# Router and shared expert of a perceiver block: the order of gated products, expert picks and down groups

## Chip, core and metric

The kernel runs as one program on one core of a Trainium2 chip. The metric is the device time of one execution in microseconds (us); the time before is the median of three runs.

## What is computed

The block is a cross attention, a self attention and a mixture of experts, each added to the residual stream of 1024 tokens of width 512. Only the mixture is touched. With `flat_x` the normalised tokens:

```python
logits = flat_x @ gate_w.T
scores = softmax(logits).T                     # 16 experts x 1024 tokens
topk_weight, topk_idx = top_k(scores, 128)     # each expert picks 128 tokens
xg = flat_x[topk_idx]
h  = gelu(xg @ Wg.T) * (xg @ Wu.T)             # per expert, 512 -> 2048
eo = (h @ Wd.T) * topk_weight                  # 2048 -> 512, scattered back by addition
shared = (gelu(flat_x @ Sg.T) * (flat_x @ Su.T)) @ Sd.T   # 512 -> 1024 -> 512, all tokens
x = x + scattered + shared
```

## The kernel before, in words

Every fp32 product is made of three fp32r products: each operand is split into a high part (a ScalarE copy) and a low part (VectorE or GpSimd subtracts the high part), and lines 43 to 45 issue low times high, high times low, high times high.

The shared expert's first half (`hidden`, line 1269) has 8 blocks `c` of 128 hidden columns. In a block there are two halves of 512 tokens; a half is 12 products of the gate weights and 12 of the up weights, into PSUM banks 0 and 1 (half 0) or 2 and 3 (half 1). ScalarE takes the gelu of the gate bank (line 1405), and VectorE multiplies it with the up bank into `c_hs` (`gated`, line 1540). So a bank is free again when the gated product of that half is done (semaphore `hs_ready`). GpSimd splits the weights of the block after next (`c_sgul` line 1670, then `c_sdl` line 1672).

The 16 rounds of `pick` (line 1542) stand in the same VectorE queue. Each finds the 8 largest scores of every expert: MAX8, FIND_INDEX8, a small COPY and CAST, MATCH_REPLACE8. Before, rounds 0 and 1 follow the products of block 0; then a loop (line 1571) runs round 2c, product (c, 0), round 2c+1, product (c, 1) for c = 1 to 7. TensorE waits ahead of block c for both products of block c-1 (line 1311).

After block 7 TensorE turns the picked weights and tokens (lines 1314, 1315). The second half of the shared expert then runs in 8 down groups of 128 tokens (line 1318): ScalarE copies `c_hsh` (line 1434), VectorE subtracts `c_hsl` (line 1580), TensorE makes 24 products, and VectorE adds them to the residual (`c_y`, line 1587, semaphore `y_ready`). SyncE stores `y`.

Behind the last add, TensorE turns the gathered rows of expert 0 (`turn_rows`, line 1331), ScalarE and VectorE split them (lines 1448, 1619), and the 16 experts follow. An expert has 4 steps `n`; a step needs a gate, an up and a down tile of 1 MB, split by ScalarE (line 1455) and VectorE (line 1615). The tiles of steps 0 and 1 of expert 0 are loaded early (SyncE, line 1217), those of steps 2 and 3 lie where the shared down weights are, so their loads stand behind the last store of `y`. TensorE's order of expert 0 is gate 0, up 0, gate 1, turn of hidden 0 (line 1349), up 1, gate 2, down 0, turn of hidden 1, `turn_rows` of expert 1, up 2, and so on.

Of the kernel before, what the change touches and what calls it, by code (L numbers as in the profile page):

```python
# [8 lines left out]
ALU = mybir.AluOpType  # L9
ACT = mybir.ActivationFunctionType  # L10
# [63 lines left out]
def steps(engine, count, step):  # L74

    step(0)
    with engine.Fori(1, count) as i:
        step(i)
# [1051 lines left out]
def mixture(nc, ps, gate, sg, su, sd, wg, wu, wd, xn_dram, out, x, ident, stats, xth, xtl, x_at, free):  # L1130
# [49 lines left out]
    assert sb.offset <= SBUF_END, sb.offset  # L1180

    with semaphores(nc, "c_") as sem:
        gate_in, s_in, sd_in = sem("gate_in"), sem("s_in"), sem("sd_in")
# [19 lines left out]
        with nc.Block() as block:  # L1203
# [64 lines left out]
            def _(pe):  # L1268
                def hidden(c, par):

                    pe.wait_ge(sgu_lo, c + 1)
                    for half in range(2):
                        at = slice(half * 512, (half + 1) * 512)
                        for a, s in ((0, sg_ps), (1, su_ps)):
                            for k in range(KD):
                                mm = products(pe, ps[:, 2 * half + a, :], (sguh[:, par, a, k, :], sgul[:, par, a, k, :]), (xth[:, k, at], xtl[:, k, at]), k == 0, k == KD - 1)
                            mm.then_inc(s, 1)
# [27 lines left out]
                mm.then_inc(turn_ps, 1)  # L1305
                pe.wait_ge(hs_ready, 2)
                hidden(1, 1)
                with pe.Fori(1, KI // 2) as cc:
                    for par in range(2):
                        c = cc * 2 + par  # L1310
                        pe.wait_ge(hs_ready, c * 2)
                        hidden(c, par)
                pe.wait_ge(removed, C // 8)
                pe.transpose(ps[:, 5, 0:E], best[:, :], ident[0:E, 0:E])
                pe.transpose(ps[:, 5, E:2 * E], best_at[:, :], ident[0:E, 0:E]).then_inc(picked_ps, 1)
                pe.wait_ge(sd_lo, KI)

                def step(gg):
                    for h_ in range(2):
                        g = gg * 2 + h_  # L1320
                        pe.wait_ge(hs_lo, g + 1)
                        if not isinstance(gg, int):
                            pe.wait_ge(y_ready, g - 1)
                        for k in range(KI):
                            mm = products(pe, ps[:, 6 + h_, :], (hsh[h_][:, k, :], hsl[h_][:, k, :]), (sdh[:, k, :], sdl[:, k, :]), k == 0, k == KI - 1)
                        mm.then_inc(down_ps, 1)

                steps(pe, G // 2, step)
                pe.wait_ge(y_ready, G)

                def turn_rows(e):
                    pe.wait_ge(gathered, (e + 1) * 16)
                    for k in range(KD):
                        mm = pe.transpose(ps[:, 6, k * P:(k + 1) * P], xg[:, k * P:(k + 1) * P], ident[:, :])  # L1334
                    mm.then_inc(xgt_ps, 1)
# [26 lines left out]
                def expert(e, par, first, last):  # L1362

                    pe.wait_ge(xgt_ready, e + 1)
                    for n in range(NI):
# [11 lines left out]
                        times_rows(e, par, n, 1)  # L1377

                turn_rows(0)
                expert(0, 0, True, False)  # L1380
                with pe.Fori(0, E // 2 - 1) as ee:
# [8 lines left out]
            def _(act):  # L1390
                def split_shared(c, par):
# [6 lines left out]
                    act.activation(sdh[:, at, :].rearrange("p a n -> p (a n)"), sd_raw[:, :], ACT.Copy).then_inc(sd_hi, 1)  # L1398

                def gelu_shared(c):  # L1400
                    for half in range(2):
                        act.wait_ge(sg_ps, 2 * c + half + 1)
                        if not isinstance(c, int) or c:
                            act.wait_ge(hs_ready, 2 * c + half - 1)
                        act.activation(gelu_s[:, half, :], ps[:, 2 * half, :], ACT.Gelu).then_inc(s_gelu, 1)

# [14 lines left out]
                with act.Fori(1, KI // 2) as cc:  # L1421
# [3 lines left out]
                    gelu_shared(cc * 2)  # L1425
                gelu_shared(KI - 1)
                act.wait_ge(hs_ready, 2 * KI)

                def step(gg):
                    for h_ in range(2):  # L1430
                        g = gg * 2 + h_
                        if not isinstance(gg, int):
                            act.wait_ge(down_ps, g - 1)
                        act.activation(hsh[h_][:, :, :], hs[:, :, bass.ds(g * P, P)], ACT.Copy).then_inc(hs_hi, 1)

                steps(act, G // 2, step)

# [6 lines left out]
                def turned_rows(e, par):  # L1444
                    act.wait_ge(xgt_ps, e + 1)
                    if not isinstance(e, int) or e >= 2:
                        act.wait_ge(u_ps, (e - 1) * NI)
                    act.activation(xgth[:, par], ps[:, 6, :].rearrange("p (k n) -> p k n", k=KD), ACT.Copy).then_inc(xgt_hi, 1)

# [13 lines left out]
                def expert(e, par, first, last):  # L1463
                    for n in range(NI):
                        if not (last and n == NI - 1):
                            for a in range(2):
                                split_weights(*((e, n + 1) if n < NI - 1 else (e + 1, 0)), a)
                        gelu_expert(e, n)
                        split_weights(e, n, 2)
                        if n:  # L1470
                            turned_hidden(e, n - 1)
                        elif not first:
                            turned_hidden(e - 1, NI - 1)
                        if n == 2 and not last:
                            turned_rows(e + 1, 1 - par)

                act.wait_ge(su_ps, 2 * KI)
                for a in range(2):
                    split_weights(0, 0, a)
                act.wait_ge(y_ready, G)  # L1480
                turned_rows(0, 0)
                expert(0, 0, True, False)
# [7 lines left out]
            def _(dve):  # L1490
# [73 lines left out]

                def pick_and_gate(c):
                    pick(c * 2)
                    gated(c, 0)
                    pick(c * 2 + 1)
                    gated(c, 1)

                with dve.Fori(1, KI) as c:
                    pick_and_gate(c)
                dve.wait_ge(picked_ps, 1)
                dve.tensor_copy(weight[:, :], ps[:, 5, 0:E]).then_inc(token_ready, 1)
                dve.tensor_copy(token[:, :], ps[:, 5, E:2 * E]).then_inc(token_ready, 1)
                def split_shared_hidden(gg, h_):
                    g = gg * 2 + h_
                    at = slice(g * P, g * P + P) if isinstance(g, int) else bass.ds(g * P, P)
                    dve.wait_ge(hs_hi, g + 1)
                    dve.tensor_tensor(hsl[h_][:, :, :], hs[:, :, at], hsh[h_][:, :, :].bitcast(F32), ALU.subtract).then_inc(hs_lo, 1)  # L1580

                def add_shared(gg, h_, more):
                    g = gg * 2 + h_
                    at = slice(g, g + 1) if isinstance(g, int) else bass.ds(g, 1)
                    dve.wait_ge(y_out[h_], gg * 16)
                    dve.wait_ge(down_ps, g + 1)
                    dve.tensor_tensor(y[:, h_, :], x[:, at, :].rearrange("p a n -> p (a n)"), ps[:, 6 + h_, :], ALU.add).then_inc(y_ready, 1)
                    if more:
                        split_shared_hidden(gg + 1, h_)

                split_shared_hidden(0, 0)
                split_shared_hidden(0, 1)

                def step(gg):
                    for h_ in range(2):
                        add_shared(gg, h_, True)
                steps(dve, G // 2 - 1, step)
                for h_ in range(2):
                    add_shared(G // 2 - 1, h_, False)

# [16 lines left out]
                def turned_rows(e, par):  # L1617
                    dve.wait_ge(xgt_hi, e + 1)
                    dve.tensor_tensor(xgtl[:, par], ps[:, 6, :].rearrange("p (k n) -> p k n", k=KD), xgth[:, par].bitcast(F32), ALU.subtract).then_inc(xgt_ready, 1)  # L1619

# [6 lines left out]
                def expert(e, par, first, last):  # L1627
                    for n in range(NI):
# [10 lines left out]
                        if not (last and n == NI - 1):  # L1639
                            for a in range(2):  # L1640
                                split_weights(*((e, n + 1) if n < NI - 1 else (e + 1, 0)), a)
# [6 lines left out]

                for a in range(2):
                    split_weights(0, 0, a)  # L1650
                turned_rows(0, 0)
                dve.wait_ge(token_ready, 2)
                dve.wait_ge(y_ready, G)
# [124 lines left out]
```

## Time and profile before

| | |
|---|---|
| median of 3 runs | 1430.77 us (1427.66 to 1437.45) |
| profiled execution | 1429.68 us |
| its span, first to last instruction | 1427.9 us |
| TensorE busy (matmul) | 1315.3 us, 92% |
| VectorE busy | 1022.8 us, 72% |
| ScalarE busy | 749.7 us, 53% |
| GpSimd busy | 322.1 us, 23% |

The times in the rows below are microseconds from the first instruction of the span. The router and the shared expert run from about 656 to 844, the experts from there to the end. "Idle before" in brackets is the time in which the engine stood still ahead of an instruction, with what ended it.

### The profile page before, as it was taken

To read this page: it belongs to the slowest core of one execution; us is meant where nothing else is said; L and a number is where in the kernel's file an instruction comes from. 1 tells how busy PE (TensorE), PEld (TensorE's weight loads), DVE (VectorE), ACT (ScalarE), POOL (GpSimd) and SP (SyncE) were. 2 spreads that over 40 slices of the span, in tenths; PEclk is the share of its full clock that TensorE was granted. 3 is DMA by queue.
4 is the path that set the end of the run, shared out by engine and by line. 5 is a ranking of instruction groups with operands and counts; after the bars stand their busy time and mean duration, and the time that the engine had idled before them with its cause. 6 is when DMAs were issued, how large, how long until landed. Compare 5 with 4: busy or idle time off the path is not lost.

```text
span 1427.9 us, 22048 instructions
## 1 busy us (share of the span) xinstructions
PE 1315.3 (92%) x7914; PEld 1115.1 (78%) x7914; DVE 1022.8 (72%) x1387; ACT 749.7 (53%) x932; POOL 322.1 (23%) x206
## 2 busy tenths in 40 slices
PE   5899999997699999796889989999999999999997
PEld 4789999996688888684567768888888888888885
DVE  6466777663346656634578449999999999999994
ACT  3455555552233443412211138777777777777772
POOL 0233333331102121101322011222222222222212
PEclk9799999999599999896989999999999999999999
DMA  7233333320211101003511039999999999999971
GB/s 235 84 90 91 89 89 89 89 67 1 52 30 57 32 29 59 30 0 107 221 41 44 30 153 420 384 369 365 378 364 382 369 364 379 360 375 377 375 277 40
DMA packets 79692, 263.77 MB, mean 185 GB/s; under 512 B 6888, under 2 KB 43144, under 8 KB 54920
## 3 DMA queue, kind: packets, MB, share of 16 engines
q1 hardware_dynamic: 76072, 254.90, 48.5%
q0 software_dynamic: 3584, 8.39, 2.5%
q8 instruction: 23, 0.38, 0.1%
q14 instruction: 13, 0.11, 0.0%
HBM read 254.68 MB, written 8.59 MB: 184 GB/s over the span
## 4 chain that ended last, share of the span: by engine, by line
PE 49%; DVE 2%; issue 2%; ACT 1%; DMA 0%; POOLq 0%; DVEq 0%; SPq 0%; ACTq 0%; POOL 0%
PE ps L43 15%; PE ps L45 15%; PE ps L44 15%; PE ps L1349 2%; DVE c_slots_lo L1615 1%; PE ps L1334 0%; DVE c_best_at L1549 0%; DVE c_hs L1540 0%; PE ps L1286 0%; DMA c_sd_raw<-in_sd 0%; DVE c_xn L1504 0%; ACT all_xth L1416 0%; DVE c_htl L1610 0%; ACT c_wdh L1455 0%; POOLq L1203 0%
## 5 line engine op out<-in xcount | busy, mean ns | idle before, releaser
L1615 DVE TENSOR_TENSOR c_slots_lo<-c_slots,c_weh 128x2048 fp32r<-128x2048 f32 x128 | 287.3, 2286 | 9.2 <-ACT c_weh L1455 9.2
L1455 ACT ACTIVATE c_weh<-c_slots 128x2048 fp32r<-128x2048 f32 x128 | 237.5, 1907 | 0.0
L43 PE MATMUL ps<-c_weh,c_xgtl 128*128 128x512 f32 x512 | 206.6, 403 | 4.3 <-DVE c_xgtl L1619 4.3
L45 PE MATMUL ps<-c_weh,c_xgth 128*128 128x512 f32 x512 | 200.6, 392 | 0.0
L44 PE MATMUL ps<-c_slots_lo,c_xgth 128*128 128x512 f32 x512 | 200.3, 391 | 0.0
L1455 ACT ACTIVATE c_wdh<-c_slots 128x2048 fp32r<-128x2048 f32 x64 | 122.9, 1920 | 136.6 <-PE ps L45 136.6
L1615 DVE TENSOR_TENSOR c_slots_lo<-c_slots,c_wdh 128x2048 fp32r<-128x2048 f32 x64 | 146.1, 2283 | 0.0
L43 PEld LDWEIGHTS ps<-c_weh,c_xgtl 128*128 128x128 f32 x512 | 96.8, 189 | 22.6 <-DVE c_xgtl L1619 4.6
L45 PEld LDWEIGHTS ps<-c_weh,c_xgth 128*128 128x128 f32 x512 | 96.6, 189 | 21.2
L44 PEld LDWEIGHTS ps<-c_slots_lo,c_xgth 128*128 128x128 f32 x512 | 97.0, 189 | 18.4
L1697 POOL TENSOR_TENSOR c_pool_stand<-ident 128x1 f32<-128x1 f32 x16 | 31.8, 1984 | 351.2 <-DVE c_eo L1625 351.2
L43 PE MATMUL ps<-c_wdh,c_htl 128*128 128x512 f32 x256 | 101.6, 397 | 1.7 <-DVE c_htl L1610 1.7
L45 PE MATMUL ps<-c_wdh,c_hth 128*128 128x512 f32 x256 | 101.4, 396 | 0.0
L44 PE MATMUL ps<-c_slots_lo,c_hth 128*128 128x512 f32 x256 | 101.2, 395 | 0.0
L715 POOL TENSOR_TENSOR cTl<-ctxT_raw,cTh 128x771 fp32r<-128x771 f32 x32 | 55.3, 1727 | 151.7 <-ACT cTh L401 151.7
L43 PE MATMUL ps<-pth,cl 128*128 128x256 f32 x192 | 58.0, 302 | 21.8 <-DVE p L600 17.6
L719 POOL TENSOR_TENSOR cl<-ctx_raw,ch 128x768 fp32r<-128x768 f32 x32 | 59.5, 1860 | 67.4 <-ACT ch L405 67.4
L411 ACT ACTIVATE prob<-prob,neg_max 128x257 f32<-128x257 f32 x64 | 32.1, 503 | 77.8 <-DVE neg_max L544 77.8
L995 DVE TENSOR_TENSOR b_qkl<-ps,b_qkh 128x512 fp32r<-128x512 f32 x32 | 22.1, 691 | 62.8 <-ACT b_qkh L917 62.3
L43 PE MATMUL ps<-all_xth,c_sgul 128*128 128x512 f32 x128 | 51.8, 405 | 15.6 <-DVE c_hs L1540 15.6
L43 PEld LDWEIGHTS ps<-c_wdh,c_htl 128*128 128x128 f32 x256 | 48.1, 188 | 13.7 <-DVE c_htl L1610 2.8
L43 PEld LDWEIGHTS ps<-pth,cl 128*128 128x128 f32 x192 | 38.1, 198 | 25.6 <-issue 24.8
(258 smaller groups left out, 3516.3 us busy)
## 6 DMA issues: line engine op xcount, KB each, us to landing
c_slots<-in_wg SPq DMA_DIRECT2D x64, 1024.0 KB, 6.8
c_slots<-in_wu SPq DMA_DIRECT2D x64, 1024.0 KB, 7.1
c_slots<-in_wd SPq DMA_DIRECT2D x64, 1024.0 KB, 6.7
ctxT_raw<-in_ctxT SPq DMA_DIRECT2D x32, 385.5 KB, 3.3
ctx_raw<-in_ctx SPq DMA_DIRECT2D x32, 384.0 KB, 3.2
b_wqk_raw<-in_attn_wq SPq DMA_DIRECT2D x10, 256.0 KB, 3.0
b_wqk_raw<-in_attn_wk SPq DMA_DIRECT2D x10, 256.0 KB, 3.3
b_wv_raw<-in_attn_wv SPq DMA_DIRECT2D x9, 256.0 KB, 4.1
```

The lines of the kernel that those rows point to most:

```text
L43: pe.matmul(out, wl, xh, start=start, stop=False)
L44: pe.matmul(out, wh, xl, start=False, stop=False)
L45: return pe.matmul(out, wh, xh, start=False, stop=stop)
L411: mm = act.activation(row, row, ACT.Exp, bias=neg_max[:, b % 2, s:s + 1], accum_out=sums[:, b % 2, s:s + 1])
L715: pool.tensor_tensor(cTl[:, b % 2, :, 0:J], ctxT_raw[:, b % 2], cTh[:, b % 2, :, 0:J].bitcast(F32), ALU.subtract).then_inc(ctxT_lo, 1)
L719: pool.tensor_tensor(cl[:, b % 2, :, :], ctx_raw[:, b % 2], ch[:, b % 2, :, :].bitcast(F32), ALU.subtract).then_inc(ctx_lo, 1)
L995: dve.tensor_tensor(qkl[:, a, at], ps[:, (6, 4)[a] + half, :], qkh[:, a, at].bitcast(F32), ALU.subtract).then_inc(qk_lo, 1)
L1349: mm = pe.transpose(ps[:, 4, k * P:(k + 1) * P], h[:, n % 2, k * P:(k + 1) * P], ident[:, :])
L1455: act.activation(hi, slots[n][:, a], ACT.Copy).then_inc(we_hi[a], 1)
L1615: dve.tensor_tensor(slots_lo[n][:, a], slots[n][:, a], hi.bitcast(F32), ALU.subtract).then_inc(we_lo[a], 1)
L1697: pool.tensor_tensor(pool_stand[:, :], ident[:, 0:1], ident[:, 0:1], ALU.mult)
```

## The change

- VectorE: product (c, half) stands ahead of picking round 2c+half, no longer behind it; in block 7 the splits of down groups 0 and 1 stand behind the products of their halves and ahead of rounds 14 and 15.
- TensorE: the wait for products of the block before is taken per half (`hs_ready` of 2c-1 ahead of half 0, 2c ahead of half 1).
- ScalarE: the high parts of down groups 0 and 1 are copied between the two gelus of block 7, since these groups need half 0 alone.
- TensorE: down group 0 goes ahead of the wait for the last picking round and of the turn of the picked tokens; the other groups follow.
- Expert 0: the gate and up tiles of steps 0 and 1 are split within down groups 0 to 3 by ScalarE and VectorE; the gathered rows are turned ahead of down group 7, into bank 4 in place of bank 6, and split there. TensorE waits for no `y_ready` ahead of expert 0; ScalarE and VectorE still do, as the experts' buffers lie over the residual.

The loads of the tiles of steps 2 and 3 keep their place behind the last store of `y`.

```diff
# TensorE
 def hidden(c, par):
     pe.wait_ge(sgu_lo, c + 1)
     for half in range(2):
+        if not (isinstance(c, int) and c == 0):
+            pe.wait_ge(hs_ready, 2 * c - 1 + half)
...
-    pe.wait_ge(hs_ready, 2)
     hidden(1, 1)
...
-            pe.wait_ge(hs_ready, c * 2)
...
+    pe.wait_ge(sd_lo, KI)
+    shared_down(0)
     pe.wait_ge(removed, C // 8)
     pe.transpose(ps[:, 5, 0:E], best[:, :], ident[0:E, 0:E])
     pe.transpose(ps[:, 5, E:2 * E], best_at[:, :], ident[0:E, 0:E]).then_inc(picked_ps, 1)
+    for g in range(1, G - 1):
+        shared_down(g)
-    steps(pe, G // 2, step)
-    pe.wait_ge(y_ready, G)
     turn_rows(0)
+    shared_down(G - 1)
     expert(0, 0, True, False)
# ScalarE
-    gelu_shared(KI - 1)
-    act.wait_ge(hs_ready, 2 * KI)
+    gelu_half(KI - 1, 0)
+    split_shared_hidden(0)
+    split_shared_hidden(1)
+    gelu_half(KI - 1, 1)
...
     act.wait_ge(su_ps, 2 * KI)
-    for a in range(2):
-        split_weights(0, 0, a)
+    for n in range(2):
+        for a in range(2):
+            split_weights(0, n, a)
+            split_shared_hidden(2 + 2 * n + a)
+    split_shared_hidden(G - 2)
+    split_shared_hidden(G - 1)
+    turned_rows(0, 0)
     act.wait_ge(y_ready, G)
-    turned_rows(0, 0)
# VectorE
-    pick(c * 2)
-    gated(c, 0)
-    pick(c * 2 + 1)
-    gated(c, 1)
+    with dve.Fori(1, KI - 1) as c:
+        for half in range(2):
+            gated(c, half)
+            pick(c * 2 + half)
+    gated(KI - 1, 0)
+    split_shared_hidden(0)
+    pick(C // 8 - 2)
+    gated(KI - 1, 1)
+    split_shared_hidden(1)
+    pick(C // 8 - 1)
...
+    for n in range(2):
+        for a in range(2):
+            g = 2 * n + a
+            add_shared(g)
+            split_shared_hidden(g + 2)
+            if g == 0:
+                dve.wait_ge(picked_ps, 1)
+                dve.tensor_copy(weight[:, :], ps[:, 5, 0:E]).then_inc(token_ready, 1)
+                dve.tensor_copy(token[:, :], ps[:, 5, E:2 * E]).then_inc(token_ready, 1)
+            split_weights(0, n, a)
+    for g in (4, 5):
+        add_shared(g)
+        split_shared_hidden(g + 2)
+    add_shared(G - 2)
     turned_rows(0, 0)
+    add_shared(G - 1)
```

## Rows read from the trace of the kernel before

**Rows 1.** Windows: busy us (instructions) of each engine, then TensorE's granted clock, DMA.
```profile
core 0: us, PE busy (x) PEld busy (x) DVE busy (x) ACT busy (x) POOL busy (x), PEclk, DMA share, GB/s
758.20:770.40 12.20, 11.16 (x49) 8.92 (x49) 10.35 (x23) 2.77 (x6) 3.65 (x2) 1.00 0.22 64
797.20:801.00 3.80, 3.79 (x9) 3.03 (x10) 1.00 (x1) 0.00 (x0) 0.18 (x1) 0.50 0.25 69
1140.00:1176.00 36.00, 36.00 (x169) 29.63 (x168) 33.99 (x23) 27.19 (x23) 8.09 (x6) 1.00 0.98 368
```

**Rows 2.** Timeline of TensorE: start, duration, line, out<-in, count, idle before.
```profile
719.00 0.79 PE L43 MATMUL ps<-all_xth,c_sgul 128*128 128x512 f32 x1 [10.44 <-DVE c_hs L1540]
733.77 0.49 PE L43 MATMUL ps<-all_xth,c_sgul 128*128 128x512 f32 x1 [1.04 <-DVE c_hs L1540]
...
797.21 0.77 PE L43 MATMUL ps<-c_sdh,c_hsl 128*128 128x512 f32 x1 [3.23 <-DVE c_hsl L1580]
844.58 0.66 PE L1334 MATMUL ps<-ident,c_xg 128*128 128x128 f32 x4 [0.85 <-DVE c_y L1587]
849.59 0.80 PE L43 MATMUL ps<-c_weh,c_xgtl 128*128 128x512 f32 x1 [4.35 <-DVE c_xgtl L1619]
...
866.36 0.50 PE L43 MATMUL ps<-c_wdh,c_htl 128*128 128x512 f32 x1 [0.25 <-DVE c_htl L1610]
...
869.70 0.60 PE L1334 MATMUL ps<-ident,c_xg 128*128 128x128 f32 x4
```

**Rows 3.** Timeline of VectorE in blocks 1, 2 and 4.
```profile
707.80 1.21 DVE L1546 MAX8 c_best<-c_score 16x8 f32<-16x1024 f32 x1
...
710.48 1.61 DVE L1551 COPY c_best<-c_best 16x8 f32 x1
712.01 0.15 DVE L1552 CAST c_best_at<-c_best_at 16x8 uint32 x1
...
713.41 0.67 DVE L1540 TENSOR_TENSOR c_hs<-c_gelu_s,ps 128x512 f32 x1
714.01 1.21 DVE L1546 MAX8 c_best<-c_score 16x8 f32<-16x1024 f32 x1
...
718.20 0.67 DVE L1540 TENSOR_TENSOR c_hs<-c_gelu_s,ps 128x512 f32 x1
...
748.56 1.22 DVE L1552 CAST c_best_at<-c_best_at 16x8 uint32 x1
```

**Rows 4.** Timeline of GpSimd in the same blocks.
```profile
709.73 2.34 POOL L1670 TENSOR_TENSOR c_sgul<-c_s_raw,c_sguh 128x1024 fp32r<-128x1024 f32 x1 [7.54 <-ACT c_sguh L1396]
712.03 1.27 POOL L1672 TENSOR_TENSOR c_sdl<-c_sd_raw,c_sdh 128x512 f32 x1
...
746.11 2.40 POOL L1670 TENSOR_TENSOR c_sgul<-c_s_raw,c_sguh 128x1024 fp32r<-128x1024 f32 x1 [8.56 <-ACT c_sguh L1396]
748.46 1.30 POOL L1672 TENSOR_TENSOR c_sdl<-c_sd_raw,c_sdh 128x512 f32 x1
```

**Rows 5.** Timeline of VectorE from the last product to the last add.
```profile
793.97 0.69 DVE L1540 TENSOR_TENSOR c_hs<-c_gelu_s,ps 128x512 f32 x1 [0.57 <-PE ps L45]
...
795.78 2.42 DVE L1580 TENSOR_TENSOR c_hsl<-c_hs,c_hsh 128x1024 fp32r<-128x1024 f32 x2 [0.96 <-ACT c_hsh L1434]
...
838.40 0.69 DVE L1587 TENSOR_TENSOR c_y<-x,ps 128x512 f32<-128x512 f32 x1 [2.98 <-PE ps L45]
...
843.84 0.69 DVE L1587 TENSOR_TENSOR c_y<-x,ps 128x512 f32<-128x512 f32 x1 [4.75 <-PE ps L45]
```

**Rows 6.** The page's costliest groups: the two halves of a weight tile's split.
```profile
L1615 DVE TENSOR_TENSOR c_slots_lo<-c_slots,c_weh 128x2048 fp32r<-128x2048 f32 x128 | 287.3, 2286 | 9.2 <-ACT c_weh L1455 9.2
L1455 ACT ACTIVATE c_weh<-c_slots 128x2048 fp32r<-128x2048 f32 x128 | 237.5, 1907 | 0.0
```

**Rows 7.** Timeline of SyncE's queue: the first load of step 2 of expert 0.
```profile
845.24 0.35 SPq L1217 DMA_DIRECT2D c_slots<-in_wg  x1
```

**Rows 8.** DMA issues from 845.1 to 845.7: that load and the next; us to landing.
```profile
c_slots<-in_wg SPq DMA_DIRECT2D x1, 1024.0 KB, 4.9
c_slots<-in_wu SPq DMA_DIRECT2D x1, 1024.0 KB, 7.0
```

More of the change, by code:

```diff
@@ L1180, in mixture, with rows_bank @@
     assert sb.offset <= SBUF_END, sb.offset
+    def rows_bank(e):
+        return 4 if isinstance(e, int) and e == 0 else 6
     with semaphores(nc, "c_") as sem:
@@ L1309, in _, with shared_down @@
                     for par in range(2):
-                        c = cc * 2 + par
-                        pe.wait_ge(hs_ready, c * 2)
[L1312 to L1326, printed above, removed]
-                steps(pe, G // 2, step)
-                pe.wait_ge(y_ready, G)
+                        hidden(cc * 2 + par, par)
+                def shared_down(g):
+                    pe.wait_ge(hs_lo, g + 1)
+                    if g >= 2:
+                        pe.wait_ge(y_ready, g - 1)
+                    for k in range(KI):
+                        mm = products(pe, ps[:, 6 + g % 2, :], (hsh[g % 2][:, k, :], hsl[g % 2][:, k, :]), (sdh[:, k, :], sdl[:, k, :]), k == 0, k == KI - 1)
+                    mm.then_inc(down_ps, 1)
                 def turn_rows(e):
@@ L1333, in turn_rows @@
                     for k in range(KD):
-                        mm = pe.transpose(ps[:, 6, k * P:(k + 1) * P], xg[:, k * P:(k + 1) * P], ident[:, :])
+                        mm = pe.transpose(ps[:, rows_bank(e), k * P:(k + 1) * P], xg[:, k * P:(k + 1) * P], ident[:, :])
                     mm.then_inc(xgt_ps, 1)
@@ L1377, in expert @@
                         times_rows(e, par, n, 1)
+                pe.wait_ge(sd_lo, KI)
+                shared_down(0)
+                pe.wait_ge(removed, C // 8)
+                pe.transpose(ps[:, 5, 0:E], best[:, :], ident[0:E, 0:E])
+                pe.transpose(ps[:, 5, E:2 * E], best_at[:, :], ident[0:E, 0:E]).then_inc(picked_ps, 1)
+                for g in range(1, G - 1):
+                    shared_down(g)
                 turn_rows(0)
+                shared_down(G - 1)
                 expert(0, 0, True, False)
@@ L1398, in split_shared, with gelu_half, split_shared_hidden @@
                     act.activation(sdh[:, at, :].rearrange("p a n -> p (a n)"), sd_raw[:, :], ACT.Copy).then_inc(sd_hi, 1)
-                def gelu_shared(c):
[L1401 to L1405, printed above, removed]
+                def gelu_half(c, half):
+                    act.wait_ge(sg_ps, 2 * c + half + 1)
+                    if not isinstance(c, int) or c:
+                        act.wait_ge(hs_ready, 2 * c + half - 1)
+                    act.activation(gelu_s[:, half, :], ps[:, 2 * half, :], ACT.Gelu).then_inc(s_gelu, 1)
+                def gelu_shared(c):
+                    gelu_half(c, 0)
+                    gelu_half(c, 1)
+                def split_shared_hidden(g):
+                    if g >= 2:
+                        act.wait_ge(down_ps, g - 1)
+                    else:
+                        act.wait_ge(hs_ready, 2 * KI - 1)
+                    if g == G // 2:
+                        act.wait_ge(hs_ready, 2 * KI)
+                    act.activation(hsh[g % 2][:, :, :], hs[:, :, g * P:(g + 1) * P], ACT.Copy).then_inc(hs_hi, 1)
                 act.wait_ge(var_done, 1)
@@ L1425, in _ @@
                     gelu_shared(cc * 2)
-                gelu_shared(KI - 1)
-                act.wait_ge(hs_ready, 2 * KI)
[L1429 to L1436, printed above, removed]
+                gelu_half(KI - 1, 0)
+                split_shared_hidden(0)
+                split_shared_hidden(1)
+                gelu_half(KI - 1, 1)
                 def gelu_expert(e, n):
@@ L1447, in turned_rows @@
                         act.wait_ge(u_ps, (e - 1) * NI)
-                    act.activation(xgth[:, par], ps[:, 6, :].rearrange("p (k n) -> p k n", k=KD), ACT.Copy).then_inc(xgt_hi, 1)
+                    if isinstance(e, int) and e == 0:
+                        act.wait_ge(hs_lo, G)
+                    act.activation(xgth[:, par], ps[:, rows_bank(e), :].rearrange("p (k n) -> p k n", k=KD), ACT.Copy).then_inc(xgt_hi, 1)
                 def split_weights(e, n, a):
@@ L1465, in expert @@
                         if not (last and n == NI - 1):
-                            for a in range(2):
+                            for a in range(0 if first and n == 0 else 2):
                                 split_weights(*((e, n + 1) if n < NI - 1 else (e + 1, 0)), a)
@@ L1477, in _ @@
                 act.wait_ge(su_ps, 2 * KI)
-                for a in range(2):
-                    split_weights(0, 0, a)
+                for n in range(2):
[5 more added lines that the diff above has]
+                turned_rows(0, 0)
                 act.wait_ge(y_ready, G)
-                turned_rows(0, 0)
                 expert(0, 0, True, False)
@@ L1563, in _ @@
                 pick(1)
-                def pick_and_gate(c):
-                    pick(c * 2)
-                    gated(c, 0)
-                    pick(c * 2 + 1)
-                    gated(c, 1)
[L1571 to L1575, printed above, removed]
@@ L1576, in split_shared_hidden @@
-                def split_shared_hidden(gg, h_):
-                    g = gg * 2 + h_
-                    at = slice(g * P, g * P + P) if isinstance(g, int) else bass.ds(g * P, P)
-                    dve.wait_ge(hs_hi, g + 1)
[L1580 to L1585, printed above, removed]
-                    dve.wait_ge(down_ps, g + 1)
-                    dve.tensor_tensor(y[:, h_, :], x[:, at, :].rearrange("p a n -> p (a n)"), ps[:, 6 + h_, :], ALU.add).then_inc(y_ready, 1)
-                    if more:
-                        split_shared_hidden(gg + 1, h_)
@@ L1591, in _, with split_shared_hidden @@
[L1591 to L1599, printed above, removed]
+                def split_shared_hidden(g):
+                    dve.wait_ge(hs_hi, g + 1)
+                    dve.tensor_tensor(hsl[g % 2][:, :, :], hs[:, :, g * P:(g + 1) * P], hsh[g % 2][:, :, :].bitcast(F32), ALU.subtract).then_inc(hs_lo, 1)
@@ new lines, in add_shared @@
+                def add_shared(g):
+                    if g >= 2:
+                        dve.wait_ge(y_out[g % 2], g // 2 * 16)
+                    dve.wait_ge(down_ps, g + 1)
+                    dve.tensor_tensor(y[:, g % 2, :], x[:, g, :], ps[:, 6 + g % 2, :], ALU.add).then_inc(y_ready, 1)
+                with dve.Fori(1, KI - 1) as c:
[3 more added lines that the diff above has]
+                gated(KI - 1, 0)
@@ L1618, in turned_rows @@
                     dve.wait_ge(xgt_hi, e + 1)
-                    dve.tensor_tensor(xgtl[:, par], ps[:, 6, :].rearrange("p (k n) -> p k n", k=KD), xgth[:, par].bitcast(F32), ALU.subtract).then_inc(xgt_ready, 1)
+                    dve.tensor_tensor(xgtl[:, par], ps[:, rows_bank(e), :].rearrange("p (k n) -> p k n", k=KD), xgth[:, par].bitcast(F32), ALU.subtract).then_inc(xgt_ready, 1)
                 def weigh(e):
@@ L1639, in expert @@
                         if not (last and n == NI - 1):
-                            for a in range(2):
+                            for a in range(0 if first and n == 0 else 2):
                                 split_weights(*((e, n + 1) if n < NI - 1 else (e + 1, 0)), a)
@@ L1647, in expert @@
                             turned_rows(e + 1, 1 - par)
-                for a in range(2):
-                    split_weights(0, 0, a)
+                for n in range(2):
[12 more added lines that the diff above has]
+                add_shared(G - 2)
                 turned_rows(0, 0)
+                add_shared(G - 1)
                 dve.wait_ge(token_ready, 2)
```

## The prediction

> **What bounds the kernel now.** I read the windows by stage first, then TensorE's timeline for its idle time, then the queues of VectorE and GpSimd beside it. From the first turn of expert 1 on, TensorE is the bound: 36.00 of 36 us busy at full clock, VectorE 33.99 [rows 1]. So what TensorE reaches earlier there moves the end one for one, as long as the weights keep up. Ahead of it, TensorE waits on VectorE in five places [rows 2]: 10.44 us ahead of block 2; 1.04 ahead of block 3, and the same row stands ahead of blocks 4 to 7, five in all; 3.23 ahead of down group 0; 4.35 ahead of expert 0, behind its row turn at 844.58; and 0.25 ahead of its first down product. Idle time costs a second time: after 3.23 us of it the granted clock is 0.50, the 1.2 GHz level, and 9 products take 3.80 us [rows 1]; the slow first products at 719.00 and 849.59 (0.79, 0.80) look the same, those after 1.04 (0.49) don't [rows 2]. The scale is a group of 24 products at full clock: 5.44 us, from two adds (843.84 less 838.40) [rows 5]. A half block is as long, a block 10.88; its period was 12.20 [rows 1].
>
> VectorE is nearly as full in the blocks: 10.35 of 12.20 [rows 1]. A product takes 0.60 of its queue (713.41 to 714.01), a round 4.19 (714.01 to 718.20) [rows 3]. Two of each make 9.58, under TensorE's 10.88. But the small copies of a round collide with GpSimd: the copy at 710.48 took 1.61 and ended with GpSimd's split of 709.73, the cast at 748.56 took 1.22 beside the split of 748.46 [rows 3, 4]. A cast without that takes 0.15 [rows 3].
>
> **The blocks.** Product (1, 0) can now start where round 2 started, 707.80, round 2 at 708.40, its copy at 711.08 (2.68 behind, as 710.48 to 707.80). GpSimd holds it until 712.05 (709.73 + 2.34) as before, so product (1, 1) starts at 713.41 as before. TensorE, which waits for the product of the same half of the block before, is released at once for block 2, half 0, and 0.80 after 713.41 for half 1 (718.20 to 719.00 is that handover) [rows 2, 3]: the 10.44 goes.
>
> What is late next is VectorE, because it starts behind. Let product (c, 1) start at s. Round 2c+1 starts at s+0.60, product (c+1, 0) at s+4.79, round 2c+2 at s+5.39, its copy at s+8.07. TensorE's half (c+1, 1) runs from s+0.80. GpSimd's split began 12.34 after a block's start (733.77 to 746.11) [rows 2, 4], so 6.8 after its second half's, s+7.65, and holds that copy to s+10.05. The round loses 2.0, and the next s is 2 × (0.60 + 4.19) + 2.0 = 11.58 later. TensorE would need 10.88, so it waits some 0.7 per block, short idles like the 1.04 that left the clock alone. This binds at blocks 2 to 5; no weights are left to split beside round 12. So s is 713.41, then four times 11.58: 759.73 for block 5, then 9.58: 769.31 for block 6, and product (7, 0) starts 4.79 later, 774.10.
>
> At this place the Trainium skill (SBUF — State Buffer, Who interferes with whom) has a rule that speaks against the change: whichever of VectorE's two-port copy and a GpSimd instruction starts first keeps the shared port for the whole instruction. By that rule the cast behind the held copy could also lose to the second split, 1.27 to 1.30 long; at 712.01 the cast got through though that split started at 712.03 [rows 3, 4], so I add nothing; by the rule at its worst four blocks lose 1.3 more, 5.2 us.
>
> **Down group 0 and the last rounds.** From product (7, 0) to the first down product it was 3.24 (793.97 to 797.21) [rows 2, 5], so group 0 starts at 777.34. TensorE ends block 7 at about 777.0 (half (6, 1) from 760.5, then three halves), so nothing is lost, where 3.23 and its clock were. Group 0 ends at 782.8. VectorE meanwhile: the low part of group 0 starts 1.81 behind the product (793.97 to 795.78) and takes 1.21 (half of 2.42) [rows 5], to 777.12; round 14 to 781.31; product (7, 1) to 781.91; low part of group 1 to 783.12; round 15 to 787.31. TensorE's queue has the wait for that last round ahead of groups 1 to 7, so it idles from 782.8 to about 787.8 (0.5 for the two small turns and the handover). That is a new wait of 5.0, longer than the 3.23, so the clock falls. The loss then was 797.21 to 843.84 less 8 × 5.44 = 3.1 [rows 2, 5]; I take 3.0.
>
> Groups 1 to 6 are 32.64, the row turn 0.45, group 7 5.44: the last add starts at 787.8 + 38.5 + 3.0 = 829.3, where it was 843.84: **14.5 earlier**.
>
> The moved splits hide: per group VectorE has add 0.69, low part 1.21, one tile 2.29 = 4.2, and ScalarE (copy 1.91 and one high part) less than that, of 5.44 [rows 5, 6]. Uncovered, the four tiles are 9.2 on VectorE. The gather has six groups to land in, the split of its rows group 7. SyncE's order stays.
>
> **Expert 0.** Time runs from the last add, t = 0. TensorE goes on at once: no 0.85, no 4.35, no slow clock. Step 2 is next: its first load issued at 1.4 (845.24) landed 4.9 later, the second, a quarter to half us behind, took 7.0 [rows 7, 8]: 6.3 and about 8.8. ScalarE takes 1.91 for each, VectorE 2.29 [rows 6]: low parts at 10.5 and 13.0, then the down tile 15.3, then the hidden's low part 0.69: 16.0. TensorE gets to that point after five groups of 2.72 and a turn of 0.44: 14.0. It waits 2.1, then one group and a turn: expert 1's row turn at 16.1 + 2.72 + 0.44 = 19.3. Before: 869.70 less 843.84 = 25.9 [rows 2, 5]. **6.6 earlier**. Whether 2.1 us of idle lowers the clock lies between 1.04 (no) and 3.23 (yes): 0 to 3.1; 1.04 is nearer, so I take 0. Later loads come every 2.5 us or so, and three feed a step of 8.7, so they gain on TensorE.
>
> The added waits are two register waits per block on TensorE; an expert's steps have more of them, and TensorE is busy without a break there [rows 1]: at most 0.1 each, under VectorE's bound.
>
> **Sum.** 14.5 + 6.6 = 21.1 off the profiled execution of 1429.68: 1408.6. The median of the runs is 1.1 above that execution; so 1409.7, rounded to **1410**.
>
> **Rivals.**
> - *Rounds free of GpSimd* (0.14): the copies fall beside the splits. For: a round's copy at s+2.7 meets none. Against: product times lock the phases. Then TensorE bounds the blocks, half (7, 0) ends near 768.6, the last round at 768.7 + 13.2 = 781.9, 5.4 earlier: 1404; with no clock drop 1401.
> - *GpSimd holds the casts too, or the clock falls in expert 0* (0.17): 5.2 or 3 more: 1413 to 1418.
> - *Expert 0 gains nothing* (0.08): the loads, still behind the last store, are what its end hangs on. For: step 2 waits on them by my own count. Against: only 2.1 of 8.7 us. 1409.7 + 6.6 = 1416.
> - *Slower* (0.05): the waits per half block break TensorE's stream so often that the granted clock falls to 0.50 through the blocks. A drop costs about 2.4 (11 or 12 products at 0.43 in place of 0.23); thirteen half blocks make 31: 1441; it decides from nine drops. Against: five idles of 1.04 left the clock at 1.00 [rows 1, 2].
> - *The rounds are not off TensorE's path*: they are not, by my own sum; the last round sets 787.8. This is in the forecast.
>
> **Chances.** Forecast (1405 to 1414) 0.56, the rivals 0.14, 0.17, 0.08 and 0.05. Range for 8 in 10: 1402 to 1419, from the first rival's 1401 to 1404 up to the second's 1418. A measurement can tell about 1% (14.3 us, 1416.5) from no change: faster than that 0.84 (forecast, first rival, most of the second), within 1% 0.11 (third and the rest of the second), slower 0.05.
>
> **What would show it.** Right: no idle of 10 us ahead of block 2; a block period near 11.6 with one copy of a round some 2 us long per block; down group 0 at about 777; TensorE idle near 5 us behind it until the last MATCH_REPLACE8, at 787; last add near 829; no wait ahead of expert 0 and one of about 2 us ahead of its first down product. Wrong: periods of 10.9 (then GpSimd held no copy); drops of the clock within blocks; idle on c_slots_lo in experts 0 and 1 (then the loads bind); a wait of a down group on c_hsl (then the moved splits don't hide).

## The result, and the profile after

The changed kernel takes 1404.68 us (median) against 1429.22 in the same runs, a ratio of 0.984 with a 95% interval of 0.981 to 0.987: by the ratio 23 us faster (19 to 27), where 21.1 off, 1410, was forecast. The median is that of three executions (1404.33 to 1411.46); a fourth took 2182.43 at a granted clock of 0.555, a slow state, and is left out of every comparison (with it the median would be 1408.07). The profiled execution took 1404.68, span 1402.9.

The earlier stages shift from one execution to the next, so the stage is best counted from its own start, the copy of the scores out of PSUM (697.44 before, 696.05 after):

| us behind the copy of the scores | before | forecast | after |
|---|---|---|---|
| product (1, 1) starts | 20.8 | 15.97 | 15.78 |
| block period | 12.20 | 11.58 | 11.36 |
| product (7, 0) starts | 91.1 | 76.7 | 75.6 |
| first down product | 99.8 | 79.9 | 78.8 |
| end of the last round | 96.0 | 89.9 | 88.5 |
| last add starts | 146.4 | 131.9 | 129.3 |
| from there to expert 1's row turn | 25.9 | 19.3 | 19.3 |

TensorE's timeline after (start, duration, line, out<-in, count, idle before), all its waits over 0.1 us from block 2 to expert 1's row turn, and that turn:

```profile
712.55 0.50 PE L43 MATMUL ps<-all_xth,c_sgul 128*128 128x512 f32 x1 [0.19 <-DVE c_hs L1553]
723.91 0.50 PE L43 MATMUL ps<-all_xth,c_sgul 128*128 128x512 f32 x1 [0.18 <-DVE c_hs L1553]
735.27 0.50 PE L43 MATMUL ps<-all_xth,c_sgul 128*128 128x512 f32 x1 [0.19 <-DVE c_hs L1553]
746.65 0.50 PE L43 MATMUL ps<-all_xth,c_sgul 128*128 128x512 f32 x1 [0.19 <-DVE c_hs L1553]
758.01 0.50 PE L43 MATMUL ps<-all_xth,c_sgul 128*128 128x512 f32 x1 [0.19 <-DVE c_hs L1553]
...
774.83 0.47 PE L43 MATMUL ps<-c_sdh,c_hsl 128*128 128x512 f32 x1 [0.20 <-DVE c_hsl L1580]
...
784.56 0.23 PE L1375 MATMUL ps<-ident,c_best 16*128 16x16 f32 x1 [4.01 <-DVE c_score L1568]
...
841.36 0.50 PE L43 MATMUL ps<-c_wdh,c_htl 128*128 128x512 f32 x1 [2.00 <-DVE c_htl L1608]
...
844.70 0.60 PE L1327 MATMUL ps<-ident,c_xg 128*128 128x128 f32 x4
```

Against [rows 2], 10.44 and the five 1.04 have become five waits of 0.18 or 0.19, each ahead of the second half of a block; 3.23 ahead of the down groups is 0.20; 4.35 ahead of expert 0 is gone. Two are new: 4.01 behind down group 0, until the last MATCH_REPLACE8 (line 1568) ends, and 2.00 ahead of expert 0's first down product, where 0.25 was. The last add stands at 825.38, so expert 1's row turn comes 19.3 behind it.

The five waits of 0.18 or 0.19 are VectorE's doing. Its timeline, and GpSimd's beside it:

```profile
708.78 1.74 DVE L1564 COPY c_best<-c_best 16x8 f32 x1
710.44 0.15 DVE L1565 CAST c_best_at<-c_best_at 16x8 uint32 x1
...
711.83 0.67 DVE L1553 TENSOR_TENSOR c_hs<-c_gelu_s,ps 128x512 f32 x1
...
719.90 1.97 DVE L1564 COPY c_best<-c_best 16x8 f32 x1
...
723.19 0.67 DVE L1553 TENSOR_TENSOR c_hs<-c_gelu_s,ps 128x512 f32 x1
...
771.66 0.67 DVE L1553 TENSOR_TENSOR c_hs<-c_gelu_s,ps 128x512 f32<-128x512 f32 x1
...
783.30 1.20 DVE L1568 MATCH_REPLACE8 c_score<-c_best,c_score 16x1024 f32<-16x1024 f32 x1
...
825.38 0.69 DVE L1586 TENSOR_TENSOR c_y<-x,ps 128x512 f32<-128x512 f32 x1 [4.22 <-PE ps L45]
```

```profile
708.10 2.40 POOL L1681 TENSOR_TENSOR c_sgul<-c_s_raw,c_sguh 128x1024 fp32r<-128x1024 f32 x1 [8.13 <-ACT c_sguh L1397]
710.46 1.30 POOL L1683 TENSOR_TENSOR c_sdl<-c_sd_raw,c_sdh 128x512 f32 x1
719.46 2.40 POOL L1681 TENSOR_TENSOR c_sgul<-c_s_raw,c_sguh 128x1024 fp32r<-128x1024 f32 x1 [7.71 <-ACT c_sguh L1397]
721.82 1.30 POOL L1683 TENSOR_TENSOR c_sdl<-c_sd_raw,c_sdh 128x512 f32 x1
```

The copies end as the first split ends (719.90 + 1.97 = 721.87; 719.46 + 2.40 = 721.86), and product (c, 1) follows 11.36 behind the one before (723.19 less 711.83). The windows (columns as in [rows 1]) show a block, the new wait, what follows it, and the stretch from expert 0's first down product to expert 1's row turn:

```profile
746.65:758.01 11.36, 11.17 (x49) 8.93 (x49) 10.90 (x23) 2.78 (x4) 3.65 (x2) 1.00 0.17 54
780.40:784.60 4.20, 0.19 (x2) 0.05 (x1) 4.08 (x12) 2.85 (x2) 0.00 (x0) 1.00 0.00 0
784.60:789.00 4.40, 4.40 (x13) 3.45 (x14) 4.00 (x5) 0.00 (x0) 2.38 (x2) 0.61 0.15 60
841.36:844.70 3.34, 3.34 (x16) 2.75 (x17) 3.34 (x3) 2.58 (x3) 0.00 (x0) 1.00 1.00 417
```

VectorE is busy 10.90 of 11.36 where it was 10.35 of 12.20 [rows 1]. During the new wait it works on (4.08 of 4.20) and TensorE doesn't; then the granted clock averages 0.61, between its two levels (0.50 is 1.2 GHz, 1.00 is 2.4 GHz). Behind the 2.00 of idle in expert 0 it stays at 1.00.

### The profile page after: what moved, and what is told of

Read it like the earlier page. It is cut to its first block, busy times and chain, and to the rows that moved or that the text cites. A ratio compares the mean times of both kernels' runs of the same rounds, so it can differ in the third digit from the quotient of the medians.

```text
span 1402.9 us, 21978 instructions
## 1 busy us (share of the span) xinstructions
PE 1307.5 (93%) x7914; PEld 1108.9 (79%) x7914; DVE 1023.7 (73%) x1387; ACT 749.9 (53%) x932; POOL 323.5 (23%) x206
## 4 chain that ended last, share of the span: by engine, by line
PE 44%; issue 4%; DVE 3%; DMA 1%; ACT 1%; DVEq 0%; SPq 0%; POOLq 0%; ACTq 0%; POOL 0%
PE ps L43 14%; PE ps L45 14%; PE ps L44 14%; PE ps L1342 2%; DVE c_best_at L1562 1%; DMA c_slots<-in_wu 1%; PE ps L1327 0%; DVE c_score L1568 0%; PE ps L1291 0%; DVE c_hs L1553 0%; DMA c_s_raw<-in_su 0%; DVE c_slots_lo L1613 0%; DVE c_xn L1517 0%; ACT all_xth L1430 0%; DVE c_hsl L1580 0%
## 5 line engine op out<-in xcount | busy, mean ns | idle before, releaser
L45 PEld LDWEIGHTS ps<-c_wdh,c_hth 128*128 128x128 f32 x256 | 48.1, 188 | 11.6
```

Source lines behind the costliest of these rows:

```text
L45: return pe.matmul(out, wh, xh, start=False, stop=stop)
```

## Experiments

Theory: the waits per half block and the early down group carry the gain in the blocks; VectorE's sum of work bounds them and sets the end of the last round; TensorE's wait for that round is a new price; preparing expert 0 early gives its 6.5 us apart from that. Rivals stand with each run. No run puts down group 0 back behind the last round, so the worth of that part is not shown; an estimate is the length of a group, 5.44, by which TensorE's 4.01 of idle would be longer without it. Times in the stage are counted from the copy of the scores, as in the table.

**The changed kernel again.**

> The changed kernel once more, as the reference for the runs beside it: 1404 to 1408 us. Its share of the gain inside the stage, from the copy of the scores to the last add, should be 129 to 130 us again, against 146.4 before; what is ahead of that copy is no part of the change and may shift by some us.

1406.78 us, 0.983 (0.981 to 0.985) of the kernel before. The last add stands 130.0 behind the copy of the scores and the copy at 702.28, not 696.05: the profiled span of 1409.8 against 1402.9 is 6.2 of shift ahead of the stage and 0.7 within it.

**Waits per block again.**

```diff
 pe.wait_ge(sgu_lo, c + 1)
+if not (isinstance(c, int) and c == 0):
+    pe.wait_ge(hs_ready, c * 2)
 for half in range(2):
-    if not (isinstance(c, int) and c == 0):
-        pe.wait_ge(hs_ready, 2 * c - 1 + half)
```

> Changed kernel with TensorE's waits per half block undone: it waits ahead of block c for both products of block c-1, as before; the order of products and rounds stays changed. Theory (the waits per half carry the gain in the blocks): idle of 4 to 5 us ahead of block 2 with the clock down behind it, block period back to 12.2 from 11.4, the wait for the last round shorter (about 2.5 in place of 4.0); 6 to 11 us slower than the changed kernel's 1404.7. Rival (the order on VectorE carries it, the finer wait adds nothing): within 2 us of the changed kernel.

1414.90 us, 0.989 (0.987 to 0.991): 8 us above the changed kernel run again (1406.78), and the last add at 138.6, 9.3 later. The theory holds, the rival falls. Its waits, from TensorE's timeline:

```profile
714.96 0.79 PE L43 MATMUL ps<-all_xth,c_sgul 128*128 128x512 f32 x1 [5.57 <-DVE c_hs L1553]
728.74 0.50 PE L43 MATMUL ps<-all_xth,c_sgul 128*128 128x512 f32 x1 [0.96 <-DVE c_hs L1553]
...
796.03 0.23 PE L1375 MATMUL ps<-ident,c_best 16*128 16x16 f32 x1 [2.14 <-DVE c_score L1568]
```

The lines show 5.57 ahead of block 2, where 4 to 5 was expected, with a slow first product (0.79), then 0.96 ahead of each later block (the period is 12.13: both products of a block are needed, and the second can only follow its end), and the wait behind group 0 cut to 2.14.

**Rounds ahead of products again.**

```diff
-gated(c, half)
-pick(c * 2 + half)
+pick(c * 2 + half)
+gated(c, half)
...
-gated(KI - 1, 0); split_shared_hidden(0); pick(C // 8 - 2)
-gated(KI - 1, 1); split_shared_hidden(1); pick(C // 8 - 1)
+pick(C // 8 - 2); gated(KI - 1, 0); split_shared_hidden(0)
+pick(C // 8 - 1); gated(KI - 1, 1); split_shared_hidden(1)
```

> Changed kernel with the order on VectorE undone: round 2c+half ahead of product (c, half) again, in block 7 too; waits per half block and all else stay. Theory (VectorE's sum of work is what counts, and the last round binds at the end): 4 us of idle and a clock drop of about 2 us come back ahead of block 2, but blocks then run at 10.9, since copies and GpSimd's splits miss each other, and round 15 stands ahead of the last product, so the 4.0 us wait behind down group 0 and its clock drop go: within 2 us of the changed kernel, 1403 to 1407. Rival (products ahead of rounds are what takes the idle time away): at least 5 us slower than the changed kernel, period above 11.4.

1405.88 us, 0.984 (0.982 to 0.986), the last add at 129.1: no difference, as the theory says. From block 2 to expert 1's row turn TensorE has just two waits over 0.1 us:

```profile
713.44 0.79 PE L43 MATMUL ps<-all_xth,c_sgul 128*128 128x512 f32 x1 [5.57 <-DVE c_hs L1553]
842.01 0.50 PE L43 MATMUL ps<-c_wdh,c_htl 128*128 128x512 f32 x1 [1.90 <-DVE c_htl L1608]
```

The 5.57 and a slow clock are back (the idle was expected to be 4), the 4.01 is gone, and the blocks run at 10.88. One detail of the expectation was wrong, that copies and splits miss each other: one copy took 2.15 and four casts took 1.23, each cast starting just behind GpSimd's second split:

```profile
730.79 1.23 DVE L1565 CAST c_best_at<-c_best_at 16x8 uint32 x1
730.72 1.28 POOL L1683 TENSOR_TENSOR c_sdl<-c_sd_raw,c_sdh 128x512 f32 x1
```

With that a block costs VectorE 9.58 + 1.08 = 10.7, still under TensorE's 10.88, so it stays hidden.

**Expert 0 prepared behind the down groups.**

```diff
-turn_rows(0)
-shared_down(G - 1)
+shared_down(G - 1)
+pe.wait_ge(y_ready, G)
+turn_rows(0)
...
-for a in range(0 if first and n == 0 else 2):
+for a in range(2):
```

with the splits of tiles and rows put behind the last add on ScalarE and VectorE.

> Changed kernel with the preparation of expert 0 undone: row turn behind the last add, gate and up tiles of steps 0 and 1 split behind it, as before. Theory: last add as in the changed kernel, then 25.9 us in place of 19.3 to expert 1's row turn: 6.5 us slower than the changed kernel, about 1411. Rival (the loads of steps 2 and 3, still behind the last store, bind expert 0 either way): not over 2 us slower.

1414.98 us, 0.989 (0.987 to 0.991). Its profile says more than its median: the last add stands at 128.8, as in the changed kernel, and expert 1's row turn 26.1 behind it in place of 19.3, 6.8 us. The rest of its 1416.60 us lies ahead of the stage (its copy of the scores is at 701.73). The waits are those of [rows 2] again:

```profile
831.31 0.66 PE L1327 MATMUL ps<-ident,c_xg 128*128 128x128 f32 x4 [0.85 <-DVE c_y L1584]
836.31 0.80 PE L43 MATMUL ps<-c_weh,c_xgtl 128*128 128x512 f32 x1 [4.34 <-DVE c_xgtl L1615]
```

So the moved splits cost the down groups nothing that shows, and the rival falls: the loads don't bind expert 0 either way.

**The last round awaited behind down group 1.**

```diff
 shared_down(0)
+shared_down(1)
 pe.wait_ge(removed, C // 8)
...
-for g in range(1, G - 1):
+for g in range(2, G - 1):
```

> Changed kernel with one edit: the wait for the last picking round and the two small turns stand behind down group 1 in place of group 0. Theory (that wait is the idle of 4.0 us and the cause of the slow clock behind it): both go, TensorE waits under 0.5 us between groups; 5.5 to 6 us faster than the changed kernel, about 1399. Rival (VectorE is late with the low parts of group 2 as well, so the idle only moves behind group 1): at most 2 us faster.

1399.69 us, 0.980 (0.978 to 0.982), the last add at 124.1, 5.2 earlier. Between the first down product and expert 0's first down product no wait over 0.1 us is left in TensorE's timeline:

```profile
774.88 0.47 PE L43 MATMUL ps<-c_sdh,c_hsl 128*128 128x512 f32 x1 [0.16 <-DVE c_hsl L1581]
835.87 0.50 PE L43 MATMUL ps<-c_wdh,c_htl 128*128 128x512 f32 x1 [1.87 <-DVE c_htl L1609]
```

The new wait and its slow clock were a real cost, 5.2 together, a little under the 5.5 to 6 expected; the rival falls, as the low part of group 2 is in time.

**GpSimd's splits cut to one column.**

```diff
-pool.tensor_tensor(sgul[:, par], s_raw[:, :, :, :], ...)
+pool.tensor_tensor(sgul[:, par, 0, 0, 0:1], s_raw[:, 0, 0, 0:1], ...)
```

and the same for the low down weights, from block 2 on.

> Changed kernel in which GpSimd's splits of the shared weights of blocks 2 to 7 are cut to one column (ScalarE fills the low down weights with a copy, the low gate and up weights keep stale values: that part of the computation is changed). Theory (the small copy of every second round waits 1.8 to 2.0 us for GpSimd's split, and VectorE so bounds the blocks at 11.4): no copy above 0.2 us, block period 10.9, last round about 5 us earlier, idle behind down group 0 under 2.5 us in place of 4.0 and less slow clock behind it; 5 to 7 us faster than the changed kernel. Rival (the held copies are hidden behind TensorE): at most 1 us faster, period unchanged.

1401.44 us, 0.980 (0.978 to 0.983), 5.3 less than the changed kernel beside it. The groups of VectorE's instructions in the blocks (count, busy us, mean ns), first of the changed kernel, then of this one:

```profile
L1564 DVE COPY c_best<-c_best 16x8 f32 x12 | 10.8, 897 | 1.7
```

```profile
L1566 DVE COPY c_best<-c_best 16x8 f32 x12 | 1.9, 159 | 1.7
```

The twelve copies lose 8.9 us. TensorE no longer waits within the blocks, the last round ends 4.8 earlier, the wait behind group 0 is 2.14. The period is 10.88, as product (c, 1) shows for two blocks in a row (749.81 less 738.93):

```profile
738.93 0.69 DVE L1555 TENSOR_TENSOR c_hs<-c_gelu_s,ps 128x512 f32 x1 [0.57 <-PE ps L45]
749.81 0.69 DVE L1555 TENSOR_TENSOR c_hs<-c_gelu_s,ps 128x512 f32 x1 [0.57 <-PE ps L45]
```

The rival falls: the held copies did bind.

**No small copies.** On the version with two groups first, the rounds write in place:

```diff
-dve.max(best8[:, :], score[:, :])
+dve.max(best[:, r * 8:r * 8 + 8], score[:, :])
...
-dve.tensor_copy(best[:, bass.ds(r * 8, 8)], best8[:, :])
-dve.tensor_copy(best_at[:, bass.ds(r * 8, 8)], best8_at[:, :])
...
+dve.tensor_copy(best_at[:, :], best_u[:, :])   # once, behind the last round
```

The loop over blocks 1 to 6 on VectorE is written out for it.

> The version with two down groups first, and in it the rounds write their eight values and indices in place, with one cast of all indices behind the last round, so that the 32 small copies go. Theory: no instruction of a round meets GpSimd's split, a round takes 3.8 us in place of 4.2 or 6, the blocks run at TensorE's 10.9: 2.5 to 3.5 us faster than the version with two down groups first (1399.7), about 1397. Rival (the finds themselves now wait for the split, or their reads of a moving slice cost as much): not faster than that version.

1399.83 us, 0.978 (0.975 to 0.980), against 0.980 (0.978 to 0.982) of the version with two groups first: the 2.5 to 3.5 us expected do not show in the medians. They do show in the stage: the last add is at 120.7 in place of 124.1, 3.4 earlier. But in the profiled execution 1.9 of it is lost again behind the last add, where expert 1's row turn comes after 21.1 in place of 19.2: the wait is 0.3 longer (2.19 against 1.87), and the granted clock fell, which costs 1.6 (4.90 from the down product to the row turn, against 3.34). Its wait and the windows from it on:

```profile
838.10 0.72 PE L43 MATMUL ps<-c_wdh,c_htl 128*128 128x512 f32 x1 [2.19 <-DVE c_htl L1610]
```

```profile
835.90:838.10 2.20, 0.01 (x1) 0.00 (x0) 2.20 (x3) 1.91 (x1) 0.00 (x0) 1.00 1.01 428
838.10:843.00 4.90, 4.90 (x17) 3.89 (x18) 4.90 (x4) 2.58 (x3) 0.00 (x0) 0.65 1.01 423
```

**The early down tile first.** On that, in step 1 of expert 0:

```diff
+if first and n == 1:
+    split_weights(e, 0, 2)          # loaded long ago
 for a in range(2):
     split_weights(e, n + 1, a)      # waits for its load
-split_weights(e, n - 1, 2)
```

> The version without small copies, and in step 1 of expert 0 VectorE splits the down tile of step 0, loaded early, ahead of the gate and up tiles of step 2, which wait for their loads. Theory (the 2.0 us ahead of expert 0's first down product are VectorE's queue behind the loads): that idle falls to about 0.4; 1.5 us faster than the version without small copies, about 1395.5. Rival (the load of step 2 itself binds): idle moves to step 2's gate products, no gain.

1395.78 us, 0.975 (0.973 to 0.977) of the kernel before, 4 less than without this edit. The wait is 0.46, and expert 1's row turn (836.93) is 17.8 behind the last add (819.14), near the 17.2 of six groups of 2.72 and two turns of 0.44:

```profile
833.59 0.50 PE L43 MATMUL ps<-c_wdh,c_htl 128*128 128x512 f32 x1 [0.46 <-DVE c_htl L1610]
...
836.93 0.60 PE L1327 MATMUL ps<-ident,c_xg 128*128 128x128 f32 x4
```

The idle was VectorE's order, not the load. In the profiled executions the row turn comes 3.3 earlier than without the edit, over the 1.5 expected, because the clock stays up too; 0.6 of that is lost by expert 2's row turn (35.84 behind expert 1's, in place of 35.28), so 2.7 is left. This is the fastest version: 34 us under the kernel before, 11 under the changed one.

## Why the prediction was right, and where its steps missed

- *Blocks.* The mechanism was right: the 10.44 goes, and VectorE becomes the bound through a small copy held by GpSimd, five times, with the casts getting through. The price was put too high. The prediction let the round lose the whole 2.0 for which the copy was held, though the round's 4.19 already holds the copy's own 0.16. The copies took 1.74 to 1.99, at most 1.8 above that, and the period was 11.36, not 11.58; over four blocks that is 0.9. The runs with cut splits and without small copies show that this bound is real: each brings the period to 10.88. One reading was off without harm: what stood at 713.41 before was product (1, 0), not (1, 1), which stood at 718.20.
- *The Trainium skill's rule* (SBUF — State Buffer, Who interferes with whom). The rule that whichever starts first keeps the shared port for the whole instruction fits the held copies: they end with GpSimd's split. Its worst case, each cast losing to the second split, 5.2 us, did not come: the five casts behind held copies took 0.15. Where the second split had already begun, as with rounds ahead of products, casts took 1.23.
- *Down groups.* The mechanism was right: group 0 starts almost without a wait (0.20), and the wait for the last round takes the place of the one removed, with a fall of the clock. The sizes were off. The last round ended 1.4 earlier than forecast, 1.1 of it from the blocks; from its end to group 1 it took 0.3 in place of 0.5; and the loss behind that was 2.1 in place of 3.0 (784.78 to 825.38 is 40.6, less seven groups and a turn, 38.5). Together the last add came 2.5 earlier than forecast. Not all of the 2.1 is the clock: with two groups first, at full clock, the like sum still leaves 0.5 (786.46 to 820.01 is 33.55, less six groups and a turn, 33.1).
- *Expert 0.* It took 19.3, as forecast, with a wait of 2.0 in place of 2.1. That the clock stayed up had been taken on nearness alone, and it was luck: in the version without small copies it fell at the same place behind 2.19, for 1.6.
- *Where the gain sits.* From the copy of the scores to the last add 17.1 (146.4 less 129.3), expert 0 6.5; 1.4 more in the two profiled executions is shift ahead of the stage, where the code is the same. The sum of 21.1 was short by 2.5 of the 23.6. The first median, 1404.68, lies just under the forecast's own 1405 to 1414, the second, 1406.78, within it.
- *What the parts are worth.* Undone alone, the waits per half block cost 9.3 in the stage and the early preparation 6.8. The order of products and rounds is worth nothing that shows once the waits are per half: it trades 5.57 ahead of block 2 for 4.01 behind group 0 and for blocks at 11.36 in place of 10.88. The prediction didn't price that part alone.

## What to carry to other kernels

When an engine waits for one of several things done by another, add up the other's whole queue over the stage: reordering it moves the waits, and only finer waits or less work remove them. Before a wait on a long chain is put into an in-order queue, look which work already released could go ahead of it: one down group moved was worth 5.2 us. Count the small copies in such a chain too: each can be held up by another engine's instruction for far longer than it takes.

## What the runs showed of the hardware that was not expected

- Idle of much the same length did and did not lower the granted clock. Behind 2.14, ahead of the two small turns, it averaged 0.66 over the next 5.0 us in both runs that had this wait (waits per block; cut splits); behind 2.19, in expert 0 (no small copies), 0.65 over 4.9. Behind 2.00 in expert 0 (the changed kernel) and 1.90, 2.11 and 2.22 (the same place in three other runs) it stayed at 1.00. What decides at this length stays open. The windows of the run with cut splits, behind 2.14 and behind 2.11:

```profile
778.94:783.94 5.00, 5.00 (x16) 3.98 (x17) 4.04 (x5) 0.75 (x1) 2.85 (x3) 0.66 0.15 56
835.85:840.00 4.15, 4.15 (x22) 3.53 (x23) 4.15 (x3) 3.39 (x3) 0.06 (x1) 1.00 1.02 426
```

- A GpSimd copy of 128 words that takes 0.18 elsewhere took 2.18 in the changed kernel, beside the first moved tile split of VectorE; here it is hidden, as the gather has 30 us.

```profile
786.46 2.18 POOL L1696 COPY c_gather_at<-c_token 128x1 uint32<-128x1 uint32 x1 [29.25 <-DVE c_token L1655]
```

- The stages ahead, the same code in all kernels, ended between 695.2 and 702.3 (start of the copy of the scores) in ten profiled executions. Two single times can differ by as much as one part of this change is worth; counting from the stage's own start is what made the parts readable.
